# Four transposes of a token group in one row, and one weight place moved by 64 bytes, in a fused SSM and mixture-of-experts kernel

## The chip, the cores and the metric

The program runs on one core of a Trainium2 chip. The metric is the device time in microseconds; the runs shown of the kernel before took 1186.7, 1189.57 and 1191.29 us, median 1189.57 us.

## The reference, cut to what matters

The input is 4 x 1024 tokens of 256 channels in float32. The first half is a state-space mixer between two layer norms. The second half, in which the change lies, is a mixture of experts:

```
xn     = layernorm(x) * gamma + beta
probs  = softmax(xn @ router_w); the two best of 8 experts, weights scaled to sum 1
swiglu(x, gu, dn): gate, up = split(x @ gu, 2); gate = clip(gate, -10, 10); return silu(gate) * up @ dn
out    = sum over e of comb[:, e] * swiglu(xn, gate_up_w[e], down_w[e]) + swiglu(xn, shared weights)
result = x + layernorm(out)
```

An expert has 256 -> 2 x 1024 -> 256 channels.

## The kernel before, in words

The mixer runs first, unrolled, each engine along a list of stages written out by hand. It also sorts the tokens by expert into a scratch tensor in HBM (`xs_scratch`). The function `experts` (from L1178 on) then works through groups of 256 tokens; a group belongs to one expert. There are `NG` = 39 groups. The first is unrolled, the others run in a loop of 19 passes with two groups each, whose buffers alternate (`par` is 0 or 1).

One group is one **turn** of eight **steps**, f = 0 to 7; step f works on the f-th 128 of the expert's 1024 hidden channels. Every product is made of three matmuls in fp32r, each operand being split into a high and a low part: high x high, high x low, low x high. In a step TensorE runs

- `gate_up(g, f)`, L1353 to L1355: 12 matmuls. The stationary operand is 128 columns of the chunk's gate or up weights, the moving one is 256 tokens of `xg_hi` or `xg_lo`.
- `down` of the chunk three steps back (`LAG` = 3, so steps 0 to 2 finish the group before), L1364 to L1366: 6 matmuls. The stationary operand is 128 tokens of the SwiGLU parts `hg_hi` or `hg_lo`, the moving one is 256 columns of the down weights `d_hi` or `d_lo`.
- at the end of steps 1 and 4, `turn_rows(g + 1, ...)`, L1341: two float32 transposes each, which turn the next group's rows (token by channel) into channel by token in `x_ps`, the first 256 columns of PSUM bank 6. Step 1 turns channels 0 to 127 (c = 0), step 4 the others (c = 1).

ScalarE reads `x_ps` twice after each turning, in its own steps 2 and 5 (`rows_hi`, L1396 and L1399: the scaled rows rounded to fp32r, and in float32), and VectorE subtracts the two in steps 3 and 6 (`rows_lo`, L1436). For the SwiGLU, VectorE clips the gate (L1463), ScalarE takes the SiLU (L1413), VectorE multiplies by the up half (L1470), ScalarE rounds the high part (L1405) and VectorE makes the low part (L1458).

SyncE's queue issues the DMAs: in step f, once `down` of the old chunk in place f is done, the next group's chunk (L1238, L1239; only where the expert changes), and in step 1, after two more waits, the rows of the group after next (L1225, L1226). GpSimd adds the finished rows to HBM (L1303). After the last group the sums are loaded, normed and stored (L1287 to L1321).

The operands lie in buffers that the mixer no longer needs. The eight chunk places: places 0 to 5 of the gate and up weights and of the down weights are in `w_both`, place 6 is in `xs_hi`, place 7 in `xs_lo`. The down weights lie at an offset of `D_AT` = 48 floats, the group's rows at `X_AT` = 48 floats in `h_hi0` and `h_hi1`. The SwiGLU parts of four steps stand side by side, 256 floats each, in `h_lo0` (high) and `h_lo1` (low), at offset `H_AT` = 0; step f uses slot f % 4. All the tiles of these operands begin at the same place within 256 bytes. Thus in every matmul of the loop the address of the moving operand and that of the stationary one stand in the same relation within 256 bytes: the moving one lies 192 bytes above the stationary one.

Of the kernel before, what the change touches and what calls it, by code (L numbers as in the profile page):

```python
# [8 lines left out]
ACT = mybir.ActivationFunctionType  # L9
# [3 lines left out]
P = 128  # L13
B, L, D, H = 4, 1024, 256, 512
E, F, FS, K = 8, 1024, 256, 2
T = B * L
DC, HC, FC, SC = D // P, H // P, F // P, FS // P
HALF = 512
# [27 lines left out]
G = 256  # L46
# [7 lines left out]
SPARE = E * CAP  # L54
WB = E * FC // B
WS = 3
X_AT, H_AT, D_AT, R_AT = 48, 0, 48, 0
GUW = 2 * 4 * P
XS = 5

# [1 line left out]
def mixer(nc, x, w_e, w_s, weights, full, consts, shared, xs_dram, x1_dram, acc_dram, fill, vec, ident,  # L62
# [3 lines left out]
    with ExitStack() as ctx:  # L66
        def sb(name, shape, dt=F32):
            return ctx.enter_context(nc.sbuf_tensor(name, shape, dt))

        def sem(name):  # L70
            return ctx.enter_context(nc.semaphore(name))
# [5 lines left out]
        h_lo = [sb(f"h_lo{i}", [P, HC, HALF], F32R) for i in range(2)]  # L77
# [11 lines left out]
        g = sb("g", [P, DC, HALF])  # L89
# [51 lines left out]
        banks = [ctx.enter_context(nc.psum_tensor(f"bank{i}", [P, HALF], F32)) for i in range(8)]  # L141
# [30 lines left out]
        h_hi_ready, h_lo_ready = sem("h_hi_ready"), sem("h_lo_ready")  # L172
# [14 lines left out]
        def free(engine, what):  # L187
# [15 lines left out]
            elif what == "acc":  # L203
                engine.wait_ge(ends_cleared, 16 * (E + 2))
                for i in range(2):
# [3 lines left out]
        flat = lambda v: v.rearrange("p a b -> p (a b)")  # L209
        quad = lambda v: v.rearrange("p (a b c) -> p a b c", a=2, b=2)  # L210
        xs_flat = [flat(v[:, :, :]) for v in (xs_hi, xs_lo)]
        d_base = (FC - 2) * GUW + D_AT
        gu_ring = [w_both[:, f * GUW:(f + 1) * GUW] for f in range(FC - 2)] + [v[:, 0:GUW] for v in xs_flat]
        d_ring = [w_both[:, d_base + f * 2 * D:d_base + (f + 1) * 2 * D] for f in range(FC - 2)]
        d_ring += [v[:, GUW + D_AT:GUW + D_AT + 2 * D] for v in xs_flat]
        u_flat, cv_flat, x_flat = flat(u[:, :, :]), flat(cv[:, :, :]), flat(x_in[:, :, :])
        x_home = [flat(v[:, :, :])[:, X_AT:X_AT + 2 * DC * G] for v in h_hi]
        h_home = [flat(v[:, :, :])[:, H_AT:H_AT + 4 * G] for v in h_lo]
        by_tile = lambda v: v.rearrange("p (t d) -> p t d", d=D)
        acc = [by_tile(flat(xnt[:, k, :, :])) for k in range(XS)] + [by_tile(x_flat[:, k * TC * D:(k + 1) * TC * D]) for k in range(2)]  # L220
        acc += [by_tile(flat(s[:, :, :]))]
# [1 line left out]
        homes = (gu_ring, d_ring, quad(u_flat[:, R_AT:R_AT + 2 * GT * ROW]), quad(x_home[0]), quad(x_home[1]),  # L223
                 u_flat[:, R_AT + 2 * GT * ROW:R_AT + 2 * GT * ROW + DC * G].rearrange("p (c g) -> p c g", g=G),
                 cv_flat[:, 0:4 * G].rearrange("p (i g) -> p i g", g=G),
                 h_home[0].rearrange("p (i g) -> p i g", g=G), h_home[1].rearrange("p (i g) -> p i g", g=G),
                 quad(cv_flat[:, 4 * G:4 * G + 2 * GT * D]), acc, x1, flat(xr[:, :, :]))
        e_sync, e_gpsimd, e_tensor, e_scalar, e_vector = experts(
            nc, ctx, w_s, xs_dram, acc_dram, x1_dram, out, group_expert, group_change, group_row, group_code, vec, ident, neg_half,
# [948 lines left out]
def experts(nc, ctx, w_s, xs_dram, acc_dram, x1_dram, out, group_expert, group_change, group_row, group_code, vec, ident, neg_half,  # L1178
# [5 lines left out]
    def sem(name):  # L1184
        return ctx.enter_context(nc.semaphore(name))

    LAG = 3
    w_gu, w_d, rows, xg_hi, xg_lo, xg_f, gate, hg_hi, hg_lo, y, acc, x1, small = homes
    gu_hi, gu_lo = [part[:, 0:4 * P] for part in w_gu], [part[:, 4 * P:8 * P] for part in w_gu]
    d_hi, d_lo = [part[:, 0:D] for part in w_d], [part[:, D:2 * D] for part in w_d]  # L1190
# [11 lines left out]
    x1_moved, out_added = sem("x1_moved"), sem("out_added")  # L1202
    sum_ready, sum_stored = sem("sum_ready"), sem("sum_stored")

    gu_ps, down_ps, x_ps = banks[0:2], [banks[2:4], banks[4:6]], banks[6]
    loaded = [sem(f"chunk_loaded{f}") for f in range(FC)]
    rows_loaded = [sem(f"x_rows_loaded{i}") for i in range(2)]
    x_turned, x_hi_ready, x_f_ready, x_lo_ready = sem("x_turned"), sem("x_hi_ready"), sem("x_f_ready"), sem("x_lo_ready")
    gu_done, down_done = sem("e_gu_done"), sem("e_down_done")
    clipped, silu_ready, h_ready = sem("e_clipped"), sem("e_silu"), sem("e_h_ready")  # L1210
    h_hi_ready, h_lo_ready, y_ready = sem("e_h_hi"), sem("e_h_lo"), sem("e_y_ready")
# [120 lines left out]
    def tensor(pe):  # L1332
        def turn_rows(g, par, c):

            if c == 0:
                pe.wait_ge(rows_loaded[par], (g_half(g, par)) * 16 + 16)
                if isinstance(g, int) and g == 0:
                    free(pe, "x_ps")
            pe.wait_ge(x_f_ready, g * DC + c + 1)
            for t in range(GT):  # L1340
                i = nc.tensor.transpose(x_ps[:, t * P:(t + 1) * P], rows[:, par, t, c * P:(c + 1) * P], ident[:, :])  # L1341
            i.then_inc(x_turned, 1)

        def gate_up(g, par, f):
            pe.wait_ge(loaded[f], 32 if isinstance(g, int) and g == 0 else g * 32)
            if f == 0:
                pe.wait_ge(x_lo_ready, g * DC + DC)
            pe.wait_ge(h_ready, g * FC + f + 1)
            for m, at in enumerate((0, 2 * P)):
                out = gu_ps[f % 2][:, m * G:(m + 1) * G]  # L1350
                for c in range(DC):
                    cols = slice(at + c * P, at + (c + 1) * P)
                    nc.tensor.matmul(out, gu_hi[f][:, cols], xg_hi[:, par, c, :], start=c == 0, stop=False)  # L1353
                    nc.tensor.matmul(out, gu_hi[f][:, cols], xg_lo[:, par, c, :], start=False, stop=False)  # L1354
                    i = nc.tensor.matmul(out, gu_lo[f][:, cols], xg_hi[:, par, c, :], start=False, stop=c == DC - 1)  # L1355
            i.then_inc(gu_done, 1)
        def down(g, par, f):
            pe.wait_ge(h_lo_ready, g * FC + f + 1)
            if f == 0:
                pe.wait_ge(y_ready, g + 1)  # L1360
            for t in range(GT):
                toks = slice(t * P, (t + 1) * P)
                out = down_ps[par][t][:, 0:D]
                nc.tensor.matmul(out, hg_hi[:, f % 4, toks], d_hi[f], start=f == 0, stop=False)  # L1364
                nc.tensor.matmul(out, hg_hi[:, f % 4, toks], d_lo[f], start=False, stop=False)  # L1365
                i = nc.tensor.matmul(out, hg_lo[:, f % 4, toks], d_hi[f], start=False, stop=f == FC - 1)  # L1366
            i.then_inc(down_done, 1)

        def turn(g, par):
            for f in range(FC):  # L1370
                gate_up(g, par, f)
                if f >= LAG:
                    down(g, par, f - LAG)
                elif not (isinstance(g, int) and g == 0):
                    down(g - 1, 1 - par, FC + f - LAG)
                if f in (1, 4):
                    turn_rows(g + 1, 1 - par, (f - 1) // 3)

        def first_turn(b, c):
            turn_rows(0, 0, c)  # L1380

        def rest():
            free(pe, "gu_ps")
            turn(0, 0)
            free(pe, "down_ps")
            with pe.Fori(0, (NG - 1) // 2) as i:
                for k in range(2):
                    turn(i * 2 + 1 + k, 1 - k)
            for f in range(FC - LAG, FC):
                down(NG - 1, (NG - 1) % 2, f)  # L1390
        return first_turn, rest

    def scalar(act):
        def rows_hi(g, par, c):
            act.wait_ge(x_turned, g * DC + c + 1)
            nc.scalar.activation(xg_hi[:, par, c, :], x_ps[:, 0:G], ACT.Identity,  # L1396
                                 bias=vec[:, V_BE + c:V_BE + c + 1],
                                 scale=vec[:, V_G + c:V_G + c + 1]).then_inc(x_hi_ready, 1)
            nc.scalar.activation(xg_f[:, c, :], x_ps[:, 0:G], ACT.Identity,  # L1399
                                 bias=vec[:, V_BE + c:V_BE + c + 1],  # L1400
                                 scale=vec[:, V_G + c:V_G + c + 1]).then_inc(x_f_ready, 1)

        def h_high(g, f):
            act.wait_ge(h_ready, g * FC + f + 1 + 2)
            nc.scalar.activation(hg_hi[:, f % 4, :], gate[:, f % 4, :], ACT.Copy).then_inc(h_hi_ready, 1)  # L1405
        def turn(g, par):
            for f in range(FC):
                if f >= 1:
                    h_high(g, f - 1)
                elif not (isinstance(g, int) and g == 0):  # L1410
                    h_high(g - 1, FC - 1)
                act.wait_ge(clipped, g * FC + f + 1)
                nc.scalar.activation(gate[:, f % 4, :], gate[:, f % 4, :], ACT.Silu).then_inc(silu_ready, 1)  # L1413
                if f in (2, 5):
                    rows_hi(g + 1, 1 - par, (f - 2) // 3)
        def first_hi(b, c):
            if c == 0:
                free(act, "xg")
            rows_hi(0, 0, c)

        def rest():
            act.sem_inc(down_done, FC)
            groups(act, turn)
            h_high(NG - 1, FC - 1)
            for c in range(NC):
                act.wait_ge(rs_ready, c + 1)
                for t in range(TC):
                    i = nc.scalar.activation(acc[c][:, t, :], acc[c][:, t, :], ACT.Identity, bias=nm[:, c, t:t + 1],
                                             scale=rs[:, c, t:t + 1])
                i.then_inc(normed, 1)  # L1430
        return first_hi, rest

    def vector(dve):
# [21 lines left out]

        def h_low(g, f):
            dve.wait_ge(h_hi_ready, g * FC + f + 1)
            nc.vector.tensor_tensor(hg_lo[:, f % 4, :], gate[:, f % 4, :], hg_hi[:, f % 4, :],  # L1458
                                    ALU.subtract).then_inc(h_lo_ready, 1)
        def turn(g, par):  # L1460
            for f in range(FC):
# [59 lines left out]
def g_half(g, par):  # L1521

    if isinstance(g, int):
        return g // 2
    return (g - par) // 2
# [55 lines left out]
```

## Time and profile before

| | us |
|---|---|
| runs shown, median (lowest to highest) | 1189.57 (1186.7 to 1191.29) |
| profiled execution, its own time | 1178.98 |
| its span, first to last instruction | 1176.9 |
| mixer, up to the first expert matmul | 461.8 |
| turns of the loop, from the first transposes to the last | 641.5 |
| after the last expert matmul | 45 |

The profiled execution is 10.6 us below the median of the runs shown. In the profile the matmuls overlap and their ends are modelled, so it is the distance from start to start that tells the pace, and not the busy time of one.

### The profile page before, as it was taken

What the parts mean: (1) busy time and instruction counts of PE and PEld (TensorE: products, weight loads), DVE (VectorE), ACT (ScalarE), POOL (GpSimd) and SP (SyncE); (2) the same over time, 40 slices, a digit from 0 to 9 for tenths busy, and PEclk for the clock granted to TensorE, in tenths of its full rate; (3) what the DMA queues carried; (4) which work ended last, traced back from release to release, by engine and by line L of the source; (5) the groups of instructions that cost most, each with busy time, mean ns of one, the idle gap of its engine ahead of it and who ended that gap; (6) DMA issues with size and microseconds to landing.
All of it is one profiled execution on the core that took longest, in us unless ns stands there. A gap on an engine that the chain in (4) does not pass through costs nothing.

```text
span 1176.9 us, 24227 instructions
## 1 busy us (share of the span) xinstructions
PE 1089.7 (93%) x7492; PEld 968.4 (82%) x7492; DVE 834.7 (71%) x2113; ACT 655.1 (56%) x1325; POOL 303.2 (26%) x358
## 2 busy tenths in 40 slices
PE   3889999999989999999999999999999999999940
PEld 2666776677767667999999999999999999999940
DVE  5986898897888667666666666666666666666645
ACT  6768867777684364444444444444444444444425
POOL 1142032733351634121122122112112211221225
PEclk9999999999999999999999999999999999999985
DMA  8664765964574789432231156556912367211239
GB/s 305 207 211 162 260 221 196 311 238 166 207 249 174 250 290 362 133 72 54 54 72 29 25 148 187 183 176 181 379 32 36 82 206 229 36 30 23 36 86 218
DMA packets 122219, 191.72 MB, mean 163 GB/s; under 512 B 9792, under 2 KB 76864, under 8 KB 122176
## 3 DMA queue, kind: packets, MB, share of 16 engines
q1 hardware_dynamic: 105760, 170.38, 42.4%
q0 software_dynamic: 16416, 20.85, 10.8%
q8 instruction: 17, 0.28, 0.1%
q14 instruction: 26, 0.21, 0.1%
HBM read 295.62 MB, written 86.41 MB: 325 GB/s over the span
## 4 chain that ended last, share of the span: by engine, by line
PE 78%; DVE 6%; DMA 4%; SPq 4%; issue 3%; ACT 3%; POOL 2%; ACTq 0%; DVEq 0%; POOLq 0%
PE bank L469 13%; PE bank L1353 11%; PE bank L1354 11%; PE bank L1355 11%; PE bank L1364 6%; PE bank L1366 6%; PE bank L1365 6%; PE bank L463 4%; PE bank L464 4%; PE bank L465 4%; DMA w_both<-w_split 2%; PE bank L1341 1%; POOL xs_scratch L1149 1%; DVE xr L1494 1%; PE bank L480 1%
## 5 line engine op out<-in xcount | busy, mean ns | idle before, releaser
L1353 PE MATMUL bank<-h_hi,w_both 128*128 128x256 f32 x936 | 267.7, 286 | 0.8 <-DMA w_both<-w_split 0.8
L1303 POOL DMA_INDIRECT acc_scratch<-cv,ids x78 | 125.5, 1609 | 550.2 <-DVE cv L1442 509.6
L1463 DVE TENSOR_SCALAR cv<-bank 128x256 f32<-128x256 f32 x312 | 132.3, 424 | 188.2 <-PE bank L1355 188.2
L1354 PE MATMUL bank<-h_hi,w_both 128*128 128x256 f32 x936 | 260.8, 279 | 0.0
L1355 PE MATMUL bank<-h_hi,w_both 128*128 128x256 f32 x936 | 260.6, 278 | 0.0
L1413 ACT ACTIVATE cv<-cv 128x256 f32<-128x256 f32 x312 | 130.4, 418 | 230.2 <-DVE cv L1463 230.2
L1405 ACT ACTIVATE h_lo<-cv 128x256 fp32r<-128x256 f32 x312 | 129.9, 416 | 114.9 <-DVE cv L1470 114.4
L1353 PEld LDWEIGHTS bank<-h_hi,w_both 128*128 128x128 f32 x936 | 176.3, 188 | 2.1 <-issue 1.9
L1355 PEld LDWEIGHTS bank<-h_hi,w_both 128*128 128x128 f32 x936 | 176.9, 189 | 0.0
L1354 PEld LDWEIGHTS bank<-h_hi,w_both 128*128 128x128 f32 x936 | 176.1, 188 | 0.0
L1470 DVE TENSOR_TENSOR cv<-bank,cv 128x256 f32<-128x256 f32 x312 | 132.6, 425 | 47.5 <-ACT cv L1413 44.1
L1366 PE MATMUL bank<-w_both,h_lo 128*128 128x256 f32 x468 | 130.4, 279 | 0.0
L1458 DVE TENSOR_TENSOR h_lo<-cv,h_lo 128x256 fp32r<-128x256 f32 x312 | 129.8, 416 | 0.7 <-ACT h_lo L1405 0.5
L1364 PE MATMUL bank<-w_both,h_lo 128*128 128x256 f32 x468 | 130.3, 278 | 0.0
L1365 PE MATMUL bank<-w_both,h_lo 128*128 128x256 f32 x468 | 130.3, 278 | 0.0
L463 PE MATMUL bank<-xs_hi,w_both 128*128 128x512 f32 x224 | 99.6, 445 | 18.2 <-DVE delta L851 8.2
L464 PE MATMUL bank<-xs_lo,w_both 128*128 128x512 f32 x224 | 89.6, 400 | 0.0
L465 PE MATMUL bank<-xs_hi,w_both 128*128 128x512 f32 x224 | 89.6, 400 | 0.0
L1366 PEld LDWEIGHTS bank<-w_both,h_lo 128*128 128x128 f32 x468 | 88.4, 189 | 0.0
L1364 PEld LDWEIGHTS bank<-w_both,h_lo 128*128 128x128 f32 x468 | 88.2, 188 | 0.0
L1365 PEld LDWEIGHTS bank<-w_both,h_lo 128*128 128x128 f32 x468 | 87.9, 188 | 0.0
L1149 POOL DMA_INDIRECT xs_scratch<-n,slot_now x64 | 69.8, 1091 | 61.6 <-DVE slot_now L989 32.6
(227 smaller groups left out, 2393.5 us busy)
## 6 DMA issues: line engine op xcount, KB each, us to landing
w_both<-w_split SPq DMA_DIRECT2D x228, 512.0 KB
w_both<-w_split SPq DMA_DIRECT2D x228, 256.0 KB
e_raw<-w_e SPq DMA_DIRECT2D x64, 384.0 KB, 3.5
w_split<-e_high SPq DMA_DIRECT2D x64, 384.0 KB, 4.0
w_split<-e_raw SPq DMA_DIRECT2D x64, 384.0 KB, 4.4
xs_hi<-w_split SPq DMA_DIRECT2D x38, 512.0 KB
xs_lo<-w_split SPq DMA_DIRECT2D x38, 512.0 KB
u<-xs_scratch SPq DMA_DIRECT2D x40, 260.0 KB, 3.2
```

The costliest lines, as they stand in the source:

```text
L463: nc.tensor.matmul(out, hi, x_hi, start=first, stop=False)
L464: nc.tensor.matmul(out, hi, x_lo, start=False, stop=False)
L465: return nc.tensor.matmul(out, lo, x_hi, start=False, stop=last)
L469: return nc.tensor.matmul(out, w, x, start=first, stop=last)
L1353: nc.tensor.matmul(out, gu_hi[f][:, cols], xg_hi[:, par, c, :], start=c == 0, stop=False)
L1354: nc.tensor.matmul(out, gu_hi[f][:, cols], xg_lo[:, par, c, :], start=False, stop=False)
L1355: i = nc.tensor.matmul(out, gu_lo[f][:, cols], xg_hi[:, par, c, :], start=False, stop=c == DC - 1)
L1364: nc.tensor.matmul(out, hg_hi[:, f % 4, toks], d_hi[f], start=f == 0, stop=False)
L1365: nc.tensor.matmul(out, hg_hi[:, f % 4, toks], d_lo[f], start=False, stop=False)
L1366: i = nc.tensor.matmul(out, hg_lo[:, f % 4, toks], d_hi[f], start=False, stop=f == FC - 1)
L1463: nc.vector.tensor_scalar(gate[:, f % 4, :], gu_ps[f % 2][:, 0:G], CLIP, -CLIP, ALU.min, ALU.max).then_inc(clipped, 1)
L1470: nc.vector.tensor_tensor(gate[:, f % 4, :], gu_ps[f % 2][:, G:2 * G], gate[:, f % 4, :], ALU.mult).then_inc(h_ready, 1)
```

## The change

The offsets of the SwiGLU parts become a list, with 16 floats (64 bytes) for place 7. The slots of these parts lie 320 floats apart in place of 256 (256 bytes of gap). The down weights of place 7 lose their offset of 48 floats, which lifts them by 64 bytes within 256. So in place 7 both operands of `down` lie 64 bytes higher within 256 than in the other places. `x_ps` becomes two halves of the bank, one for each c; all four transposes stand at the end of step 1. TensorE waits once for both halves to be read, and ScalarE, from the second group on, for all four transposes. ScalarE's and VectorE's own steps stay where they were.

```diff
-X_AT, H_AT, D_AT, R_AT = 48, 0, 48, 0
+X_AT, D_AT, H_AT, R_AT = 48, 48, (0, 0, 0, 0, 0, 0, 0, 16), 0
...
-        d_ring += [v[:, GUW + D_AT:GUW + D_AT + 2 * D] for v in xs_flat]
+        d_ring += [v[:, GUW + at:GUW + at + 2 * D] for v, at in zip(xs_flat, (D_AT, 0))]
...
-        h_home = [flat(v[:, :, :])[:, H_AT:H_AT + 4 * G] for v in h_lo]
+        h_from = [f % 4 * (G + HALF // 8) + H_AT[f] for f in range(FC)]
+        h_home = [[flat(v[:, :, :])[:, at:at + G] for at in h_from] for v in h_lo]
...
-    gu_ps, down_ps, x_ps = banks[0:2], [banks[2:4], banks[4:6]], banks[6]
+    gu_ps, down_ps = banks[0:2], [banks[2:4], banks[4:6]]
+    x_ps = [banks[6][:, c * G:(c + 1) * G] for c in range(DC)]
...
-            pe.wait_ge(x_f_ready, g * DC + c + 1)
+            pe.wait_ge(x_f_ready, c + 1 if isinstance(g, int) and g == 0 else g * DC + 1)
             for t in range(GT):
-                i = nc.tensor.transpose(x_ps[:, t * P:(t + 1) * P], rows[:, par, t, c * P:(c + 1) * P], ident[:, :])
+                i = nc.tensor.transpose(x_ps[c][:, t * P:(t + 1) * P], rows[:, par, t, c * P:(c + 1) * P], ident[:, :])
...
-                nc.tensor.matmul(out, hg_hi[:, f % 4, toks], d_hi[f], start=f == 0, stop=False)
+                nc.tensor.matmul(out, hg_hi[f][:, toks], d_hi[f], start=f == 0, stop=False)
...
-                if f in (1, 4):
-                    turn_rows(g + 1, 1 - par, (f - 1) // 3)
+                if f == 1:
+                    for c in range(DC):
+                        turn_rows(g + 1, 1 - par, c)
...
-            act.wait_ge(x_turned, g * DC + c + 1)
-            nc.scalar.activation(xg_hi[:, par, c, :], x_ps[:, 0:G], ACT.Identity,
+            act.wait_ge(x_turned, c + 1 if isinstance(g, int) and g == 0 else g * DC + DC)
+            nc.scalar.activation(xg_hi[:, par, c, :], x_ps[c], ACT.Identity,
```

## Rows read from the trace of the kernel before

**Rows 1.** The profile's page: busy time by engine, share of the span, count.
```profile
PE 1089.7 (93%) x7492; PEld 968.4 (82%) x7492; DVE 834.7 (71%) x2113; ACT 655.1 (56%) x1325; POOL 303.2 (26%) x358
```
**Rows 2.** Busy time by engine in the loop's stretch; then PEclk, DMA share, GB/s.
```profile
482.00:1123.50 641.50, 640.58 (x5535) 639.60 (x5535) 417.38 (x1161) 309.46 (x748) 119.14 (x74) 1.00 0.39 106
```
**Rows 3.** Order of time, TensorE: two steps' starts, transposes between, two steps' starts.
```profile
803.88 0.28 PE L1353 MATMUL bank<-h_hi,w_both 128*128 128x256 f32 x1
...
806.00 0.28 PE L1353 MATMUL bank<-h_hi,w_both 128*128 128x256 f32 x1
...
808.12 0.39 PE L1341 MATMUL bank<-ident,u 128*128 128x128 f32 x2
...
816.76 0.28 PE L1353 MATMUL bank<-h_hi,xs_hi 128*128 128x256 f32 x1
...
818.80 0.28 PE L1353 MATMUL bank<-h_hi,xs_lo 128*128 128x256 f32 x1
```
**Rows 4.** Groups of instructions, 912.0 to 917.8 us, with mean ns.
```profile
L1355 PEld LDWEIGHTS bank<-h_hi,w_both 128*128 128x128 f32 x11 | 2.1, 192 | 0.0
L1354 PEld LDWEIGHTS bank<-h_hi,w_both 128*128 128x128 f32 x11 | 2.1, 188 | 0.0
...
L1365 PE MATMUL bank<-w_both,h_lo 128*128 128x256 f32 x4 | 1.1, 281 | 0.0
```
**Rows 5.** The same view, 884.5 to 893.8 us.
```profile
L1365 PE MATMUL bank<-w_both,h_lo 128*128 128x256 f32 x8 | 2.2, 276 | 0.0
...
L1355 PEld LDWEIGHTS bank<-h_hi,w_both 128*128 128x128 f32 x10 | 1.9, 188 | 0.0
```
**Rows 6.** The same view, whole loop, 482.0 to 1123.5 us.
```profile
L1365 PE MATMUL bank<-w_both,h_lo 128*128 128x256 f32 x448 | 124.7, 278 | 0.0
...
L1341 PE MATMUL bank<-ident,u 128*128 128x128 f32 x152 | 29.1, 272 | 0.9 <-DMA u<-xs_scratch 0.9
```
**Rows 7.** Order of time, TensorE, around one pair of transposes.
```profile
814.37 0.28 PE L1366 MATMUL bank<-w_both,h_lo 128*128 128x256 f32 x1
814.49 0.38 PE L1341 MATMUL bank<-ident,u 128*128 128x128 f32 x2
814.63 0.37 PE L1353 MATMUL bank<-h_hi,w_both 128*128 128x256 f32 x1
814.84 0.28 PE L1354 MATMUL bank<-h_hi,w_both 128*128 128x256 f32 x1
```
**Rows 8.** Order of time, ScalarE: first and last of the four readings of `x_ps` in one turn.
```profile
501.96 0.55 ACT L1396 ACTIVATE h_hi<-bank,vec 128x256 fp32r<-128x256 f32 x1
...
508.81 0.55 ACT L1399 ACTIVATE u<-bank,vec 128x256 f32<-128x256 f32 x1
```
**Rows 9.** Order of time, SyncE's queue: the load of the third group's rows.
```profile
479.30 0.39 SPq L1226 DMA_DIRECT2D u<-xs_scratch  x1
```
**Rows 10.** Order of time, TensorE, after a wait for weights behind transposes.
```profile
791.07 0.38 PE L1353 MATMUL bank<-h_hi,w_both 128*128 128x256 f32 x1 [0.19 <-DMA w_both<-w_split]
...
791.52 0.28 PE L1353 MATMUL bank<-h_hi,w_both 128*128 128x256 f32 x1
...
791.75 0.28 PE L1355 MATMUL bank<-h_hi,w_both 128*128 128x256 f32 x1
```
**Rows 11.** The same view, after a wait for weights with no transposes before it.
```profile
841.02 0.38 PE L1353 MATMUL bank<-h_hi,w_both 128*128 128x256 f32 x1 [0.42 <-DMA w_both<-w_split]
...
841.48 0.28 PE L1353 MATMUL bank<-h_hi,w_both 128*128 128x256 f32 x1
...
841.71 0.28 PE L1355 MATMUL bank<-h_hi,w_both 128*128 128x256 f32 x1
```
**Rows 12.** TensorE's busy time, PEclk, DMA share and GB/s while an expert's weights load.
```profile
946.30:951.70 5.40, 5.40 (x50) 1.00 1.07 400
```
**Rows 13.** The page's DMA issues: weights, KB each.
```profile
w_both<-w_split SPq DMA_DIRECT2D x228, 512.0 KB
w_both<-w_split SPq DMA_DIRECT2D x228, 256.0 KB
```

More of the change, by code:

```diff
@@ L225, in mixer @@
                  cv_flat[:, 0:4 * G].rearrange("p (i g) -> p i g", g=G),
-                 h_home[0].rearrange("p (i g) -> p i g", g=G), h_home[1].rearrange("p (i g) -> p i g", g=G),
+                 h_home[0], h_home[1],
                  quad(cv_flat[:, 4 * G:4 * G + 2 * GT * D]), acc, x1, flat(xr[:, :, :]))
@@ L1363, in down @@
                 out = down_ps[par][t][:, 0:D]
-                nc.tensor.matmul(out, hg_hi[:, f % 4, toks], d_hi[f], start=f == 0, stop=False)
-                nc.tensor.matmul(out, hg_hi[:, f % 4, toks], d_lo[f], start=False, stop=False)
-                i = nc.tensor.matmul(out, hg_lo[:, f % 4, toks], d_hi[f], start=False, stop=f == FC - 1)
+                nc.tensor.matmul(out, hg_hi[f][:, toks], d_hi[f], start=f == 0, stop=False)
+                nc.tensor.matmul(out, hg_hi[f][:, toks], d_lo[f], start=False, stop=False)
+                i = nc.tensor.matmul(out, hg_lo[f][:, toks], d_hi[f], start=False, stop=f == FC - 1)
             i.then_inc(down_done, 1)
@@ L1394, in rows_hi @@
         def rows_hi(g, par, c):
-            act.wait_ge(x_turned, g * DC + c + 1)
-            nc.scalar.activation(xg_hi[:, par, c, :], x_ps[:, 0:G], ACT.Identity,
+            act.wait_ge(x_turned, c + 1 if isinstance(g, int) and g == 0 else g * DC + DC)
+            nc.scalar.activation(xg_hi[:, par, c, :], x_ps[c], ACT.Identity,
                                  bias=vec[:, V_BE + c:V_BE + c + 1],
                                  scale=vec[:, V_G + c:V_G + c + 1]).then_inc(x_hi_ready, 1)
-            nc.scalar.activation(xg_f[:, c, :], x_ps[:, 0:G], ACT.Identity,
+            nc.scalar.activation(xg_f[:, c, :], x_ps[c], ACT.Identity,
                                  bias=vec[:, V_BE + c:V_BE + c + 1],
@@ L1404, in h_high @@
             act.wait_ge(h_ready, g * FC + f + 1 + 2)
-            nc.scalar.activation(hg_hi[:, f % 4, :], gate[:, f % 4, :], ACT.Copy).then_inc(h_hi_ready, 1)
+            nc.scalar.activation(hg_hi[f], gate[:, f % 4, :], ACT.Copy).then_inc(h_hi_ready, 1)
         def turn(g, par):
@@ L1457, in h_low @@
             dve.wait_ge(h_hi_ready, g * FC + f + 1)
-            nc.vector.tensor_tensor(hg_lo[:, f % 4, :], gate[:, f % 4, :], hg_hi[:, f % 4, :],
+            nc.vector.tensor_tensor(hg_lo[f], gate[:, f % 4, :], hg_hi[f],
                                     ALU.subtract).then_inc(h_lo_ready, 1)
```

## The prediction

> **What bounds the kernel now.** I read the page's first part, then the stretches by stage, then the order of time on TensorE, then the groups. TensorE is busy for 1089.7 of 1176.9 us, the next engine for 834.7 [rows 1]. In the loop over the groups it is busy for 640.58 of 641.50 us at granted clock 1.00, while VectorE has 417 and ScalarE 309 [rows 2]. So in the loop nothing but TensorE counts, and what TensorE can still win is not idle time: it is the distance from one matmul to the next. That is what the reader is to look for in the order of time, and it has two values. From 803.88 to 806.00 us a step of 18 matmuls takes 2.12 us, 117.8 ns for each; from 816.76 to 818.80 us the same step takes 2.04 us, 113.3 ns for each [rows 3]. Operands, shapes and clock are the same. Between the two steps lie transposes (808.12). I call the two paces slow and fast; they differ by 0.08 us a step. Read in this way through all 38 turns of the loop, every stretch between two rows of transposes keeps one pace from its first steps to its last, and a new pace is drawn only at transposes: of the 74 rows of transposes in the trace that have a stretch on both sides, 39 are followed by a fast stretch and 35 by a slow one, whatever came before (slow to fast 19, slow to slow 17, fast to fast 20, fast to slow 18).
>
> The groups show what goes with it. In a slow stretch one of three weight loads takes 192 ns and the others 188; in a fast one all take 188 [rows 4, 5]. The modelled length of a matmul is 281 ns in the slow and 276 ns in the fast stretch [rows 4, 5], so the mean over the loop tells the shares: L1365, which is never next to a transpose, has 124.7 us over 448, or 278.3 ns [rows 6], and (278.3 - 276) / 5 = 0.47 of the steps are slow. The loop has 38 x 8 = 304 steps: 143 slow, 161 fast. Slow pace costs 143 x 0.08 = 11.4 us now; there is 161 x 0.08 = 12.9 us more to lose.
>
> **The change part by part.** Sums are made against the profiled execution's 1178.98 us (span 1176.9 and 2.1 around it). That lies 10.6 us below the median of the runs shown. If all 304 steps were slow, its time would be 1178.98 + 12.9 = 1191.9; the three runs shown (1186.7 to 1191.29) lie just below that. I take this as the likeliest reason for the gap (the runs drew the slow pace more often), and come back to it.
>
> *Transposes in one row.* A pair costs this: from the last matmul before it to the second after it are 814.84 - 814.37 = 0.47 us [rows 7], of which two matmul distances, 0.23, would be there anyway; so 0.24 us, twice a turn. Two more transposes in the same row follow at their own distance: the pair's width of 0.38 less one length of 0.27 [rows 6, 7] is 0.11 us each. The row of four costs 0.24 + 0.22 = 0.46 in place of 0.48 us: 0.02 x 38 = 0.8 us gained, with nothing to 1.5 us as bounds (a switch between float32 and fp32r that cost nothing, or 0.04 us).
>
> *The waits.* TensorE's new wait asks for both readings of the last turning; behind it all of step 2 would be queued. The last of these readings starts at 508.81 us [rows 8], the next row of transposes stands at the end of the next step 1, about 7 us later; no wait, and if that cover went, every microsecond late would cost 38 us in all. ScalarE's wait for all four is over when step 2 of TensorE begins, and ScalarE comes to its reading after the SiLU of that step: nothing. The second half now stays in the bank until step 5; no other instruction of the loop writes there, so neither gain nor loss. SyncE's wait for `x_turned` ends in step 1 rather than 4, but the queue stands first in front of the wait for the down products of place 1, which ends in step 4 as before: rows and weights are issued as before, some 0.2 us earlier. The third group's rows, the only ones that TensorE waits for (0.9 us [rows 6]), are issued at 479.30 [rows 9], long after their transposes at 465 and 471; the earlier end of that wait gains nothing.
>
> *Slots 320 floats apart, place 7 lifted by 64 bytes.* Same instructions, same sizes. VectorE, ScalarE and DMAs have no reason to change. For TensorE the relation between moving and stationary address inside each matmul stays, place 7 included. It changes at two seams a turn: the first `down` weights of place 7 are loaded beside gate_up's last moving operand, 128 instead of 192 bytes apart within 256, and the next gate weights beside place 7's down weights, 0 apart. These seams come in step 2, twelve matmuls behind the row of transposes, and hold for seven and a third steps. No row shows such a seam. Its cost is bounded by the pace alone: all steps fast, -11.4 us, or all slow, +12.9 us. I take the side near to fast, for this reason: slow pace shows itself as a weight load that is held up once in three [rows 4], so two streams meet that in fast pace pass each other; a shift of one against the other should part a pair that meets sooner than it should bring together a pair that does not, as the fast one has come through every step between two transposes unchanged. A second draw behind each transpose that leaves fast stretches alone and draws anew for slow ones gives a quarter slow; one that always parts gives nearly none. I take one tenth slow, 30 steps: 113 x 0.08 = 9.0 us gained.
>
> Sum: 1178.98 - 9.0 - 0.8 = 1169.2 us on the profile's own footing. If three quarters of the 10.6 us gap are slow pace too, which then vanishes, the runs' median stands 2.6 us above: 1172 us.
>
> A rule speaks against this. The Trainium skill, "SBUF — State Buffer", section "Who interferes with whom", says that TensorE has two read ports, one for the moving operand and one for weight loads, independent of each other, and that it never waits on anyone. By that rule a shift of 64 bytes can't matter and the sum would be 0.8 us alone. Against it stand the 192 ns loads of the slow stretches.
>
> **The rivals.**
> *The shift does nothing; the pace is drawn at each row of transposes as now.* For it: a wait of TensorE with no transposes before it did not change the pace (841.48 to 841.71 is 0.23 for two, slow as before [rows 11]), whereas the waits behind transposes were followed by the fast one (791.52 to 791.75 [rows 10]; so in all four such cases). Only transposes, then, may set it. Half the stretches slow: 0.47 to 0.5, so 1178 to 1180 on the profile's footing, and up to the median less 0.8, 1188.8, if the runs draw as they did. The rule above is the reason for this one.
> *The seam brings the slow pace.* Each turn passes the same seam, so one outcome can repeat 38 times: 304 slow steps, 1178.98 + 12.9 - 0.8 = 1191.1 us; on the median's footing, if its gap is something else, 1201.7. This is the slower side. It decides once more than 0.47 + 6.7 / 24.3 = 0.75 of the steps are slow (6.7 us being half a per cent and the 0.8 gained; 24.3 us is 304 x 0.08). For it: 17 of 36 slow stretches were followed by a slow one. Against it: nothing in the trace makes slow likelier than fast.
> *Fast turns meet the weight loads.* An expert's weights are 8 x 768 KB [rows 13], 6.3 MB; at 400 GB/s [rows 12] 15.7 us, against 8 x 2.04 + 0.46 = 16.8 us for a fast turn. It just fits; the seven changes of expert already cost waits of 0.2 to 0.6 us, and 0.5 us more at each would take 3.5 us. Inside the range, not a case of its own.
>
> **How the numbers follow.** Mostly fast 0.54: 1167 (none slow) to 1179 us (a tenth slow, the whole gap kept), its own range 1164 to 1180. Shift without effect 0.25: 1178 to 1189. Seam brings slow 0.21: 1191 to 1202. A measurement of this kernel can tell about 0.5 per cent from no change, so faster is below 1183.6 and slower above 1195.5. Faster: 0.52 of the first and 0.07 of the second, 0.59. Slower: 0.14 of the third (the part in which the median isn't slow pace already) and 0.01. Same: the rest, 0.26. Range 1163 to 1195: it leaves out the upper half of the third case and a little below.
>
> **What would show it.** Right: in the order of time from step 3 on 2.04 us a step in nearly every turn, turns of 16.8 us, no weight load group with a mean of 192 ns, L1365 at 276 to 277 ns, one row of four transposes a turn. The first twelve matmuls behind the transposes may still be slow; a change of pace at place 7's six matmuls would show the seam at work. Wrong: pace kept across place 7 (no effect), 281 ns nearly everywhere (seam brings slow), TensorE waiting before L1341 or L1353 for ScalarE or weights.

## The result: faster by half to one per cent, and the profile after

The changed kernel takes 1182.89 us (median of 10 runs, 1178.18 to 1189.2), the kernel before 1188.4 us in the runs beside it (10 runs, 1185.15 to 1198.64): ratio 0.9948, 95% interval 0.9924 to 0.9972. A second measurement of the same kernel (first experiment) gives 1180.56 against 1191.47 us, ratio 0.9903 (0.9879 to 0.9927). The forecast was 1172 us (-17.6), so the direction is right, but 5.5 us of the gain came in the first measurement and 10.9 us in the second.

The profiled execution of the changed kernel takes 1178.18 us with a span of 1176.1, no more than 0.8 us below that of before. Busy time by engine, beside [rows 1]:

```profile
PE 1082.1 (92%) x7492; PEld 960.9 (82%) x7492; DVE 833.3 (71%) x2113; ACT 654.7 (56%) x1325; POOL 295.9 (25%) x358
```

TensorE is busy 7.6 us less, with the same 7492 matmuls. The loop did become what was forecast. The order of time on TensorE in the kernel after (start, length, operation), beside [rows 3, 7]:

```profile
804.94 0.28 PE L1355 MATMUL bank<-h_hi,xs_lo 128*128 128x256 f32 x1
...
806.98 0.28 PE L1355 MATMUL bank<-h_hi,w_both 128*128 128x256 f32 x1
...
809.02 0.28 PE L1355 MATMUL bank<-h_hi,w_both 128*128 128x256 f32 x1
...
811.07 0.60 PE L1343 MATMUL bank<-ident,u 128*128 128x128 f32 x4
811.42 0.37 PE L1355 MATMUL bank<-h_hi,w_both 128*128 128x256 f32 x1
811.63 0.28 PE L1356 MATMUL bank<-h_hi,w_both 128*128 128x256 f32 x1
...
812.88 0.28 PE L1366 MATMUL bank<-xs_lo,h_lo 128*128 128x256 f32 x1
...
813.47 0.28 PE L1368 MATMUL bank<-xs_lo,h_lo 128*128 128x256 f32 x1
813.58 0.29 PE L1355 MATMUL bank<-h_hi,w_both 128*128 128x256 f32 x1
```

Steps of 2.04 us (804.94, 806.98, 809.02), one row of four transposes, eleven gate matmuls at (812.88 - 811.63) / 11 = 113.6 ns, then the down matmuls of place 7, (813.47 - 812.88) / 5 = 118 ns, and the next step fast again. So it is in nearly every turn from the third on. In every second turn four of the first gate matmuls behind the row still start 117 to 123 ns apart. In two turns (the 23rd and 31st), behind a step 1 that took 2.6 and 2.7 us instead of 2.4, all of step 2 is slow, and the steps behind place 7 are fast again. The groups of the loop without its first turns, 520.0 to 1123.5 us (count, then busy time and mean ns), show the same, beside [rows 4 to 6]:

```profile
L1367 PE MATMUL bank<-w_both,h_lo 128*128 128x256 f32 x428 | 118.1, 276 | 0.0
...
L1367 PE MATMUL bank<-xs_lo,h_lo 128*128 128x256 f32 x72 | 20.2, 281 | 0.0
...
L1367 PEld LDWEIGHTS bank<-xs_lo,h_lo 128*128 128x128 f32 x72 | 13.7, 190 | 0.0
```

The L1367 matmuls of the places in `w_both` are at 276 ns; those of place 7 (`xs_lo`) at 281, with weight loads of 190 ns where the other two lines of place 7 have 188.

Where, then, is the gain in the profiled execution? Four starts on TensorE answer it: the first expert matmul, the wait in the second turn, and the first matmul behind the step 1 row in the third turn and in the last. First the kernel after, then the kernel before without its wait, which [rows 6] has (0.9 us):

```profile
466.27 0.47 PE L1355 MATMUL bank<-h_hi,w_both 128*128 128x256 f32 x1
...
489.30 0.65 PE L1343 MATMUL bank<-ident,u 128*128 128x128 f32 x4 [2.96 <-DMA u<-xs_scratch]
...
508.12 0.37 PE L1355 MATMUL bank<-h_hi,w_both 128*128 128x256 f32 x1
...
1116.61 0.37 PE L1355 MATMUL bank<-h_hi,w_both 128*128 128x256 f32 x1
```

```profile
461.76 0.47 PE L1353 MATMUL bank<-h_hi,w_both 128*128 128x256 f32 x1
...
499.51 0.36 PE L1353 MATMUL bank<-h_hi,w_both 128*128 128x256 f32 x1
...
1116.84 0.36 PE L1353 MATMUL bank<-h_hi,w_both 128*128 128x256 f32 x1
```

| stretch | before, us | after, us | difference |
|---|---|---|---|
| mixer, up to the first expert matmul | 461.76 | 466.27 | +4.5 |
| from there to the third turn's row | 37.75 | 41.85 | +4.1 |
| 36 turns, row to row | 617.33 (17.148 each) | 608.49 (16.903 each) | -8.8 |
| the rest | 60.1 | 59.5 | -0.6 |

The loop gave 8.8 us; the mixer, whose instructions are the same, and the first turns took it back in this execution. In the mixer one idle stretch of TensorE stands out, which the profiled execution of the kernel before does not have there; the profile shows nothing that it waits for:

```profile
330.62 0.80 PE L464 MATMUL bank<-xs_hi,w_both 128*128 128x512 f32 x1 [3.52 <-issue]
```

In the second turn TensorE waits 2.96 us for the third group's rows, and then its granted clock is at the lower level. TensorE's busy time by stretch, with PEclk, DMA share and GB/s at the end of the line:

```profile
480.00:486.00 6.00, 6.00 (x55) 6.00 (x55) 3.76 (x11) 2.51 (x6) 0.00 (x0) 1.00 0.83 288
490.30:493.70 3.40, 3.40 (x19) 3.40 (x18) 1.33 (x5) 1.03 (x3) 0.00 (x0) 0.51 0.03 9
```

19 matmuls start in 3.4 us instead of some 30: 1.3 us more, which with the 2.1 us more of waiting is 3.3 of the 4.1. SyncE's queue shows why the rows come late: they are issued when the padding stores into `xs_scratch` have landed (its wait at L1227 is for these DMAs, 2.0 us), so [rows 9] answers to this pair:

```profile
473.34 8.58 SPq L450 DMA_DIRECT2D xs_scratch<-pad  x8
...
486.30 0.39 SPq L1228 DMA_DIRECT2D u<-xs_scratch  x1
```

The padding starts 7.1 us behind the first expert matmul here, 4.4 us before (466.14 against 461.76).

### The profile page after: what moved, and what is told of

Same layout as the page of the kernel before. It is cut to its first block, busy times and chain, and to the rows that moved or that the text cites. A ratio compares the mean times of both kernels' runs of the same rounds, so it can differ in the third digit from the quotient of the medians.

```text
span 1176.1 us, 24151 instructions
## 1 busy us (share of the span) xinstructions
PE 1082.1 (92%) x7492; PEld 960.9 (82%) x7492; DVE 833.3 (71%) x2113; ACT 654.7 (56%) x1325; POOL 295.9 (25%) x358
## 4 chain that ended last, share of the span: by engine, by line
PE 74%; DVE 7%; issue 4%; DMA 4%; SPq 4%; POOL 3%; ACT 3%; another core or an unknown queue 0%; ACTq 0%; DVEq 0%; POOLq 0%
PE bank L1355 11%; PE bank L1356 11%; PE bank L1357 11%; PE bank L470 10%; PE bank L1368 6%; PE bank L1366 6%; PE bank L1367 6%; PE bank L464 4%; PE bank L466 4%; PE bank L465 4%; POOL xs_scratch L1150 2%; PE bank L1343 1%; DMA w_both<-w_split 1%; DVE xr L1497 1%; DVE a_cum L875 1%
## 5 line engine op out<-in xcount | busy, mean ns | idle before, releaser
L1305 POOL DMA_INDIRECT acc_scratch<-cv,ids x78 | 121.0, 1552 | 549.5 <-DVE cv L1445 509.3
L1367 PE MATMUL bank<-w_both,h_lo 128*128 128x256 f32 x468 | 129.2, 276 | 0.0
L1367 PEld LDWEIGHTS bank<-w_both,h_lo 128*128 128x128 f32 x468 | 87.9, 188 | 0.0
L1150 POOL DMA_INDIRECT xs_scratch<-n,slot_now x64 | 67.4, 1053 | 62.1 <-DVE slot_now L990 33.1
```

The costliest lines, as they stand in the source:

```text
L1367: nc.tensor.matmul(out, hg_hi[f][:, toks], d_lo[f], start=False, stop=False)
```

## The experiments

The theory on record after the result had two parts: the 64 bytes at place 7 (the seam) end the slow pace in every turn, and the rest of the forecast gain was never there, since the gap between the profiled execution and the median is not pace. Rivals: the row of four alone does it, or the gap of 64 floats between the slots.

Below, a step counts as slow if the median distance of its matmuls is 116 ns or more (301 steps, from step 2 of the second turn to step 6 of the last); turns are the mean of the 36 turns of the table above. The 20 and 18 slow steps of the changed kernel's first and third executions are all step 2's: place 7's own matmuls together with slow gate matmuls just behind the row lift the median there.

| execution profiled | its time | first expert matmul | to the third turn's row | turn | slow of 301 steps |
|---|---|---|---|---|---|
| before | 1178.98 | 461.8 | 37.7 | 17.148 | 146 |
| before, second | 1187.55 | 466.1 | 41.0 | 17.169 | 151 |
| before, third | 1186.82 | 469.9 | 37.8 | 17.136 | 147 |
| after | 1178.18 | 466.3 | 41.9 | 16.903 | 20 |
| after, second | 1188.98 | 474.9 | 42.6 | 16.923 | 43 |
| after, third | 1183.96 | 473.3 | 39.4 | 16.938 | 18 |
| row of four alone | 1174.96 | 466.8 | 39.2 | 16.877 | 0 |
| the same, second | 1179.73 | 472.3 | 37.6 | 16.882 | 9 |
| the same, third | 1183.97 | 474.5 | 38.3 | 16.930 | 55 |
| row of four, no gap | 1182.40 | 474.0 | 37.4 | 16.915 | 17 |
| shift alone | 1184.83 | 465.8 | 40.5 | 17.122 | 121 |
| row at step 2, seam at place 0 | 1186.47 | 475.9 | 40.1 (row a step later) | 16.969 | 36 |
| two rows of four | 1194.26 | 471.1 | 38.3 | 17.300 | 12 |
| one pair a turn | 1179.98 | 472.2 | 37.6 | 16.902 | 103 |

**The changed kernel again.** No edit.

> The changed kernel a second time. Theory (the seam of place 7 sets the fast pace in every turn; what the forecast gained too much lies outside the loop): turns of 16.83 us again from the third on, mean matmul of L1367 276 ns, ratio 0.993 to 0.997; TensorE waits 2 to 4 us for the third group's rows again, with its clock at half for 3.4 us behind it. Rival (that wait is chance, and so is the pace): a wait near the 0.9 us of the kernel before, or turns of 17.0 us and more, ratio anywhere from 0.985 to 1.0.

Ratio 0.9903 (0.9879 to 0.9927), 1180.56 us against 1191.47, a larger gain than the theory's range; turns take 16.923 us, not 16.83. TensorE waits 2.8 us for the rows, and from 498.3 to 501.7 us its granted clock is 0.53, as the theory has it. The profiled execution happened to take the slow pace in its first turns, and so shows the seam at work. TensorE, the first gate matmuls of step 7 of the second turn and step 0 of the third, the third turn's row, then the first gate matmuls of its steps 4 and 5:

```profile
510.77 0.28 PE L1355 MATMUL bank<-h_hi,xs_lo 128*128 128x256 f32 x1
...
512.89 0.28 PE L1355 MATMUL bank<-h_hi,w_both 128*128 128x256 f32 x1
...
517.14 0.60 PE L1343 MATMUL bank<-ident,u 128*128 128x128 f32 x4
...
521.73 0.28 PE L1355 MATMUL bank<-h_hi,w_both 128*128 128x256 f32 x1
...
523.77 0.28 PE L1355 MATMUL bank<-h_hi,w_both 128*128 128x256 f32 x1
```

2.12 us a step before (510.77 to 512.89), 2.04 from step 4 on (521.73 to 523.77). From there nearly every second row of four (15 in all) was followed by twelve slow gate matmuls (step 2 of 2.207 us, of 2.177 in the turns between), and each time the steps behind place 7 were fast. Only the passage in the second turn, at the lower clock, left the pace slow.

**The row of four alone**, the 64 bytes taken out:

```diff
-X_AT, D_AT, H_AT, R_AT = 48, 48, (0, 0, 0, 0, 0, 0, 0, 16), 0
+X_AT, D_AT, H_AT, R_AT = 48, 48, (0, 0, 0, 0, 0, 0, 0, 0), 0
...
-        d_ring += [... for v, at in zip(xs_flat, (D_AT, 0))]
+        d_ring += [... for v, at in zip(xs_flat, (D_AT, D_AT))]
```

> The four transposes in one row, slots 320 floats apart, but place 7 without the 64 bytes. Theory: without the seam the pace is drawn once a turn and kept for the whole turn; 0.3 to 0.7 of the steps slow, L1367 at 277.5 to 279.5 ns, turns of 16.8 or 17.4 us, ratio 0.998 to 1.003. Rival (the row of four itself leads to the fast pace, the 64 bytes do nothing): turns of 16.8 us throughout, L1367 at 276 ns, ratio as the changed kernel's, 0.995.

Ratio 0.9912 (0.9888 to 0.9937), 1180.87 us: as fast as with the seam, and in the profiled execution all 301 steps are fast. My theory that the seam is needed fell here. TensorE, steps 1, 3 and 4, with the row at the end of step 1:

```profile
503.62 0.28 PE L1355 MATMUL bank<-h_hi,w_both 128*128 128x256 f32 x1
505.67 0.60 PE L1343 MATMUL bank<-ident,u 128*128 128x128 f32 x4
...
508.15 0.28 PE L1355 MATMUL bank<-h_hi,w_both 128*128 128x256 f32 x1
510.19 0.28 PE L1355 MATMUL bank<-h_hi,w_both 128*128 128x256 f32 x1
```

This could be one lucky course of the pace; two more executions follow.

> The row of four without the 64 bytes of place 7, a second execution. Theory now (the row of four has two courses, one that gives the fast pace in every turn and one that gives the slow pace in every other turn, chosen by how the first turns go; the seam is what ends the slow one after 12 matmuls): either 0 slow steps as in the first execution or close to half of them slow, whole turns at 17.4 us; nothing between. Rival (a row of four always leads to the fast pace): 0 slow steps.

> The row of four without the 64 bytes, a third execution: as the second, 0 slow steps or close to half of them (theory), always 0 (rival).

9 and 55 slow steps: neither the theory nor the rival held. In the third one three of the first turns and four behind a stretched step (2.56 us from 831 us on, where 2.40 is usual) are slow; otherwise the pace is fast and stays so. Groups of that execution, 855 to 888 us and 907 to 940 us:

```profile
L1367 PE MATMUL bank<-w_both,h_lo 128*128 128x256 f32 x24 | 6.7, 281 | 0.0
...
L1367 PE MATMUL bank<-w_both,h_lo 128*128 128x256 f32 x24 | 6.6, 276 | 0.0
```

So the row of four leads into the fast pace and mostly keeps it; it loses it more often where a wait disturbs the row; without the seam an execution spends 0 to 55 steps, up to 4.4 us, on the way there.

**The same without the gap between the slots:**

```diff
-        h_from = [f % 4 * (G + HALF // 8) + H_AT[f] for f in range(FC)]
+        h_from = [f % 4 * G + H_AT[f] for f in range(FC)]
```

> The row of four alone, with neither the 64 bytes nor the slots 320 floats apart (slots of 256 as in the kernel before). Theory: the gap does nothing; 0 or close to half of the steps slow, as the row of four without the shift. Rival (the gap is what made that one fast): slow and fast turns in another share, 0.2 to 0.4 or over 0.6.

17 slow steps, turns of 16.915 us, within what the row alone shows (0 to 55): the gap does nothing that can be seen.

**The shift alone**, transposes in pairs at steps 1 and 4 as before (`x_ps` and its waits too), with gap and 64 bytes:

```diff
-                if f == 1:
-                    for c in range(DC):
-                        turn_rows(g + 1, 1 - par, c)
+                if f in (1, 4):
+                    turn_rows(g + 1, 1 - par, (f - 1) // 3)
```

> Place 7 with the 64 bytes and slots 320 floats apart, but the transposes in two pairs at the ends of steps 1 and 4 as in the kernel before. Theory: the seam in step 2 makes steps 3 and 4 fast in every turn, the pair of step 4 draws the pace of the five steps that follow; so 0.2 to 0.45 of the steps slow, none of them step 3 or 4, ratio 0.997 to 1.0. Rival (the row of four does it): 0.4 to 0.6 slow, steps 3 and 4 among them, ratio 1.0.

Ratio 0.9964 (0.9944 to 0.9985), 1186.8 us, just below the expected range. Its interval lies above those of the two kernels with the row measured beside it, though it overlaps that of the changed kernel's first measurement (0.9924 to 0.9972). TensorE, a pair at step 4, two steps behind it, the pair at step 1, two steps behind place 7:

```profile
529.43 0.38 PE L1343 MATMUL bank<-ident,u 128*128 128x128 f32 x2
...
531.77 0.28 PE L1355 MATMUL bank<-h_hi,xs_hi 128*128 128x256 f32 x1
533.89 0.28 PE L1355 MATMUL bank<-h_hi,xs_lo 128*128 128x256 f32 x1
...
540.25 0.39 PE L1343 MATMUL bank<-ident,u 128*128 128x128 f32 x2
...
542.56 0.29 PE L1355 MATMUL bank<-h_hi,w_both 128*128 128x256 f32 x1
544.62 0.28 PE L1355 MATMUL bank<-h_hi,w_both 128*128 128x256 f32 x1
```

Slow behind the pair at step 4 (2.12 us), fast behind the seam (2.06, with the first matmuls behind place 7; step 4 has the usual 2.04). From the third turn on, steps 3 and 4 are fast in every turn, and the pair at step 4 brings the slow pace back in 20 of 38 turns. So the seam does set the fast pace by itself, until the next pair. The gap is not what does it: with pairs and the gap but no 64 bytes (one pair once a turn, below) slow stretches pass through steps 3 and 4. But the shift alone brings little: its 36 turns take 616.4 us, those of the kernel before 616.9 to 618.1, those of the row alone 607.6 to 609.5. Where the rest of its measured 4.7 us lies, its profile doesn't show.

**The row at step 2, the seam at place 0**, to take away the second turn's wait:

```diff
-                if f == 1:
+                if f == 2:
                     for c in range(DC):
                         turn_rows(g + 1, 1 - par, c)
```

with ScalarE's readings in steps 3 and 5, and the 64 bytes moved from place 7 to place 0.

> The row of four at the end of step 2 in place of 1, the 64 bytes in place 0 in place of 7, so that the seam follows the row in step 3 as before; ScalarE's first reading in step 3, VectorE's first low part in step 4. It is to take away the wait for the third group's rows, which come as late as before but are wanted a step (2.04 us) later. Theory (that wait and the half clock behind it are what the fast loop doesn't win back at its start): wait 0 to 1.5 us, no half clock behind it, turns of 16.83 us, ratio 0.986 to 0.991 against the changed kernel's 0.990 to 0.995. Rival (the wait is covered by the weights that come later anyway): the wait turns up at L1355 for weights or the ratio stays at 0.990 to 0.995.

The wait is gone (37.7 us from the first expert matmul to step 2 of the third turn), but TensorE waits 2.5 us for weights later, turns take 16.969 us where 16.83 was expected, and the ratio is 0.9919 (0.9883 to 0.9954), 1181.09 us. That is the rival's case: no version that beats the changed kernel.

**Each pair issued twice**, a row of four at both steps, in the kernel before:

```diff
-            for t in range(GT):
+            for t in (0, 1, 0, 1):
                 i = nc.tensor.transpose(x_ps[:, t * P:(t + 1) * P], ...)
```

> The kernel before, but each of its two transposes at steps 1 and 4 is issued twice (rows of four, twice a turn, the second pair writing the same values again). Theory A (a row of four, as such, is followed by the fast pace once the course has settled): nearly all stretches fast, under 0.15 slow, from some early turn on; the two rows cost 2 x 0.22 us a turn more, so turns of 17.15 - 0.45 x 0.65 (8 steps at 0.08, less the slow half) + 0.44, about 17.2 to 17.3 us. Theory B (it is the once-a-turn course, 24 steps between rows instead of 12, that settles): the slow share stays between 0.3 and 0.7 here, turns of 17.55 us.

12 of 301 steps slow where the kernel before has 146 to 151, turns of 17.300 us: the longer rows cost what was expected, and the pace is fast. TensorE, the row at step 4 with steps 6 and 7 behind it, the row at step 1 with steps 3 and 4:

```profile
550.08 0.60 PE L1341 MATMUL bank<-ident,u 128*128 128x128 f32 x4
...
552.57 0.28 PE L1353 MATMUL bank<-h_hi,xs_hi 128*128 128x256 f32 x1
554.61 0.28 PE L1353 MATMUL bank<-h_hi,xs_lo 128*128 128x256 f32 x1
...
560.74 0.60 PE L1341 MATMUL bank<-ident,u 128*128 128x128 f32 x4
...
563.25 0.28 PE L1353 MATMUL bank<-h_hi,w_both 128*128 128x256 f32 x1
565.29 0.28 PE L1353 MATMUL bank<-h_hi,w_both 128*128 128x256 f32 x1
```

**One pair once a turn**, with SyncE's and ScalarE's counts of transposes set to match:

```diff
                 if f == 1:
-                    for c in range(DC):
+                    for c in range(1):
                         turn_rows(g + 1, 1 - par, c)
```

> The row-of-four kernel without the 64 bytes, but from the second group on only channels 0 to 127 are transposed (one pair, once a turn; the other half of the bank keeps the first group's columns, so the output is not the reference's). Theory A: a pair is followed by either pace, the slow share stays between 0.3 and 0.7, turns of 16.88 - 0.22 + 0.3 = 16.9 to 17.0 us. Theory B (once a turn settles, whatever the row's length): under 0.15 slow after some turns, turns of 16.65 us.

103 of 301 slow, turns of 16.902 us, and no settling, as theory A has it. TensorE, fast before a pair, slow behind it, in the eighth turn:

```profile
591.04 0.28 PE L1355 MATMUL bank<-h_hi,w_both 128*128 128x256 f32 x1
593.08 0.38 PE L1343 MATMUL bank<-ident,u 128*128 128x128 f32 x2
...
597.54 0.28 PE L1355 MATMUL bank<-h_hi,w_both 128*128 128x256 f32 x1
599.66 0.28 PE L1355 MATMUL bank<-h_hi,w_both 128*128 128x256 f32 x1
```

So without a seam it is the length of the row, not how often it comes. Counted over the executions, with rows beside a wait left out: behind a pair (three executions of the kernel before), fast stays fast 53 times and turns slow 56 times, slow turns fast 54 and stays slow 52. Behind a row of four without a seam (five executions: three of the row alone, one without the gap, one with the pairs doubled), fast stays fast 183 times and turns slow 4 times, slow turns fast 10 and stays slow 3. Behind the 23 rows of four beside a wait, the pace was slow 5 times. With the seam in the turn the row of four does worse: of the rows with a fast stretch before them, 18 of 109 in the three executions of the changed kernel (15 of them in the second) and 10 of 33 with the seam at place 0 were followed by a slow one, which lasted until the seam.

These counts are not counts of independent draws. Written out from the distances, S for a slow step and a point for a fast one, steps 0 to 7 of each turn, the kernel before runs through this from turn 26 on:

```
turns 26 to 29, then 30 to 33, then 34 to 37
..SSSSSS SSSSS... .....SSS SS......
```

From turn 26 to 38, and from turn 8 to 14, all three of its executions are the same, step for step. It is a course that repeats every four turns; half of its steps are slow, and of its eight pairs of transposes two fall under each of the four counts. That is where the even counts come from. The shift alone mostly runs a course of two turns, and the row of four without a seam settles into one with no slow stretch.

**The kernel before, twice more, and the changed one a third time.** No edit.

> The kernel before a second time, for its trace. Theory: 0.4 to 0.55 of the loop's steps slow again, and where its time differs from the first profile's by some us, the difference lies in the mixer and the first two turns, with stretches at half clock. Rival (the forecast's: the runs above the profiled one drew the slow pace more often): over 0.7 of the steps slow in an execution of 1186 us or more.

> The kernel before once more. If the distance between its executions is not the loop's pace but the mixer and the first turns (theory now): slow share 0.45 to 0.55 whatever the time, loop turns of 17.12 to 17.18 us, and the execution's time differs from 1178.98 us by what the first gate matmul (461.8 us there) and the stretch from it to the next turn (37.7 us there) are later, to 1.5 us. If it is pace (the prediction's term): a time of 1187 us would show 0.8 slow and turns of 17.38 us.

> The changed kernel once more. Theory: turns of 16.90 to 16.93 us, no slow step beyond step 2's and the first turn's; the wait for the third group's rows between 0 and 3 us, the first gate matmul anywhere between 462 and 476 us, and the time follows those two. Rival (the course of the pace differs from execution to execution): more than a tenth of the steps from step 3 on slow.

The second execution of the kernel before takes 1187.55 us, near the median, and its pace is that of the first (151 slow steps against 146): its down matmuls, 490 to 1130 us, beside 278 in [rows 6]; then its starts, as above:

```profile
L1365 PE MATMUL bank<-w_both,h_lo 128*128 128x256 f32 x446 | 124.2, 279 | 0.0
```

```profile
331.23 0.59 PE L463 MATMUL bank<-xs_hi,w_both 128*128 128x512 f32 x1 [2.81 <-issue]
...
466.07 0.47 PE L1353 MATMUL bank<-h_hi,w_both 128*128 128x256 f32 x1
...
488.11 0.43 PE L1341 MATMUL bank<-ident,u 128*128 128x128 f32 x2 [1.92 <-DMA u<-xs_scratch]
...
507.08 0.36 PE L1353 MATMUL bank<-h_hi,w_both 128*128 128x256 f32 x1
...
1125.15 0.36 PE L1353 MATMUL bank<-h_hi,w_both 128*128 128x256 f32 x1
```

Of the 8.6 us more, 4.3 are in the mixer, 3.3 in the first turns, 0.7 in 36 turns. The third one: 1186.82 us, mixer 8.2 later, first turns the same, turns 0.4 us less in all. The gap is not pace. The third execution of the changed kernel behaves like its first from the third turn on; its turns are a little above the expectation (16.938 us), and TensorE waits for weights 2.4 us in all instead of 1.2.

## Why the prediction was right and wrong

**The step that failed is the last term of the sum**: "If three quarters of the 10.6 us gap are slow pace too, which then vanishes". The sum's own part was -9.8 us, measured -8.8 in 36 turns. Put on the median it would have read 1189.57 - 9.8 = 1179.8 us, against 1182.89 and 1180.56 measured. The further 8 us never existed as pace: the kernel before at 1187.55 and 1186.82 us has 151 and 147 slow steps of 301, like the profiled one at 1178.98 us with 146. What made that execution quick is mostly its mixer: no idle stretch of 2.8 to 3.7 us ending between 329 and 335 us, which all thirteen other executions have, and less time at the lower clock level (between 325 and 375 us a mean granted clock of 0.97, against 0.83 to 0.93 in the others). Part of this could have been read in the first trace: the pace is not drawn at each pair, as the prediction took it, but runs through a course of four turns, half of them slow, and runs with nearly all steps slow would have needed another course. It could also have been seen that the three runs shown agree within 0.4% and lie away from the profile, and that all the difference was put on the one mechanism under study.

**The pace: right in size, wrong for the most part in the cause.** The two paces, their size (0.08 us a step) and the gain from nine tenths fast were right: 113 x 0.08 = 9.0 forecast, some 11 us measured as pace (146 steps to none beyond step 2), less the seam's price. But it was put on the seam alone. The runs show that both set the fast pace, the seam until the next pair (shift alone) and the row of four for most of the loop (row alone), and that the row, priced at a mere 0.8 us, brings nearly all of the gain: 36 turns of 607.6 to 609.5 us with the row alone and 608.5 to 609.8 with both, 616.4 with the shift alone, 616.9 to 618.1 before. That the 9.0 us came out is luck in so far as they came from another part of the change. The prediction read in the trace that the pace is drawn at transposes, yet took the new row as one more draw of the same kind; the trace of before has no row of four, and this was an unknown to be bounded like the seam. The rival "the shift does nothing; the pace is drawn at each row as now" fell on both halves: the shift alone makes steps 3 and 4 fast, and the row of four does not lead to the slow pace as the pairs did. It was right in that the 64 bytes are not needed for the gain. "The seam brings the slow pace" holds for place 7's own six matmuls only.

**The row's own cost: right.** 0.46 us forecast; with the row a step takes 2.40 instead of 2.04 us and the next, without a seam, 2.14 (row alone): 0.36 + 0.10 = 0.46. The saving against two pairs is less than 0.8 us, close to nothing: a pair inside a slow stretch costs some 0.22 (a step with a pair 2.26 us, the next 2.20, against 2.12 each), one inside a fast stretch 0.24 (2.18 and 2.14, against 2.04 each).

**The seam's price was left out.** Its two crossings make place 7's matmuls slow in every turn: steps 2 and 3 together take 2.170 + 2.059 us, without the seam 2.143 + 2.040, so 0.046 us a turn, 1.7 us in all. It buys back what the row alone loses on the way (0 to 4.4 us in four executions). The two kernels' ratios, 0.9903 and 0.9912, do not differ measurably: the seam is an insurance that costs about its worth.

**The rule against an effect of addresses.** The Trainium skill, "SBUF — State Buffer", section "Who interferes with whom", has the moving operand and the weight loads on independent ports. Against that, the changed kernel and the row of four alone differ in nothing but addresses, and place 7's matmuls start 118 ns apart in the one, 113.3 in the other. The measurement decides for an effect of the addresses; what inside the engine makes it stays open.

**The waits.** TensorE's new wait for ScalarE never shows: all idle time before the transposes is for the DMA of the third group's rows. That DMA's issue hangs on the padding stores, not on the transposes, as forecast; but 0.9 us was taken as its size, and it is 0 to 3.0 us from execution to execution, in the kernel before too (0.9, 1.9, 0.3). From the first expert matmul to the third turn's row the changed kernel took 41.9, 42.6 and 39.4 us, the one before 37.7, 41.0 and 37.8, the kernels with the row alone 37.4 to 39.2: not the row's doing, and whether the changed kernel is truly later by some 2 us there isn't settled. "Fast turns meet the weight loads" is seen, small: 0.8 us of waits for weights in the loop before (0.4 and 1.3 in the further executions), 1.2, 1.3 and 2.4 after.

The loop's -8.8 us lies just inside both measured intervals (-9.0 to -3.3 us around -5.5, and -14.4 to -8.7 us around -10.9); how much of their distance from one another is the mixer's scatter (461.8 to 475.9 us over the fourteen profiles) the runs cannot tell.

## What to carry to other kernels

When a bound engine shows two paces for the same instruction, find the event at which the pace changes and treat every change to that event (here the length of the row of transposes) as an unknown of the full size, not only the change that was meant. Write the pace out step by step: an order that repeats is a course, not a draw, and its share holds in every run that keeps the course. Before the distance between one profile and the median is put down to the mechanism under study, locate it: it may lie in a stage that the change never touches, and a second execution of the kernel before, read by stage, settles it. A forecast by differences should stand on the median, not on a lucky profile.

## What the hardware showed that was not expected

- Two float32 transposes among fp32r matmuls are followed by either pace, in a course of four turns, half slow, that three executions share step for step. Four in a row, with no seam in the turn and no wait beside them, keep the fast pace 183 times in 187; with the seam, 28 of 142 were followed by the slow pace. The counts were measured, the reason wasn't found.
- A shift of both operands by 64 bytes in one place of eight sets the fast pace for all that follows until the next transposes, at the price of that place's own matmuls (118 instead of 113 ns).
- A wait of TensorE of 2.96 us (after) and one of 1.92 us (before, second) were each followed by some 3.4 us at a granted clock of 0.51 and 0.57, about the 1.2 GHz level; one of 2.24 us (after, third) and one of 2.45 us (shift alone) were not (1.00 from 495.9 to 499.3 us and from 489.3 to 492.7 us). The wait's length alone doesn't decide it.
